# Later rows, a later turn and a later product for the third layernorm of a convolution and mixture kernel

## The diff under test

The two LN3 steps of PE, the centring product `tokens3(n - 3)` and the turn `channels(3, n - 4)`, both go behind the second tile of the experts (`between[1]`), in this order and ahead of the turn of the gates. Before, the product stood behind the first tile and the turn ahead of the first. ACT's `normalise3` moves from the end of unit n (for group n - 3) to the next unit (so it is written there for n - 4), behind the silus and the exponential. `squares(n - 1)` comes next, and only then the copy of LN3's turn, with `normalise(n - 1)`, `copy_gates` and `squares3(n - 3)` behind it. No instruction is added or removed; DVE, POOL and SP keep their lists.

```diff
--- before.py
+++ after.py
@@ -575,11 +575,11 @@
                     turn_logits(ROUTES_OF[ROUTE_SLOT[n - 1]][0])
                 if 2 <= n + 1 < UNITS:
                     hidden_routed(n + 1)
-                if 0 <= n - 4 < GROUPS:
-                    channels(3, n - 4)
                 between = {t: [] for t in range(TILES)}
                 if 0 <= n - 3 < GROUPS:
-                    between[0].append(lambda: tokens3(n - 3))
+                    between[1].append(lambda: tokens3(n - 3))
+                if 0 <= n - 4 < GROUPS:
+                    between[1].append(lambda: channels(3, n - 4))
                 if n - 1 in ROUTE_SLOT:
                     between[1].append(lambda: turn_gates(ROUTE_SLOT[n - 1]))
                 if n in TURN_SLOT:
@@ -839,9 +839,12 @@
                 if n - 1 in ROUTE_SLOT:
                     exponentials(ROUTE_SLOT[n - 1])
                 if 0 <= n - 4 < GROUPS:
+                    normalise3(n - 4)
+                if n:
+                    squares(n - 1)
+                if 0 <= n - 4 < GROUPS:
                     copy_channels(3, n - 4)
                 if n:
-                    squares(n - 1)
                     normalise(n - 1)
                 if n - 1 in ROUTE_SLOT:
                     copy_gates(ROUTE_SLOT[n - 1])
@@ -853,8 +856,6 @@
                     squares3(n - 3)
                 for k in TURN_SLOT.get(n, ()):
                     copy_channels(1, k)
-                if 0 <= n - 3 < GROUPS:
-                    normalise3(n - 3)
 
             for i in range(BLOCKS):
                 keep_filter(i)
```

## The computation

```python
x = _layernorm(x + _L0_attn_ref(x, t))       # causal convolution along the tokens, by FFT
x = _layernorm(x + _L0_ffn_ref(x, ...))      # shared SwiGLU + 8 experts, top 2 of a softmax
x = _layernorm(x + _L1_attn_ref(x, ...))     # convolution with a decaying complex exponential
x = _layernorm(x + _L1_ffn_ref(x, ...))      # the same kind of experts with other weights
```

## Baseline

| | us |
|---|---|
| median of 3 runs | 307.79 |
| lowest and highest run | 307.54, 309.17 |
| the profiled execution, device time | 307.22 |
| its span, first to last instruction | 305.4 |
| TensorE busy | 282.2 (92%) |
| VectorE busy | 233.5 (76%) |
| ScalarE busy | 156.7 (51%) |
| GpSimd busy | 145.4 (48%) |

### Its profile

How to read it: one execution, slowest core, us unless ns; L and a number is a source line. 1 busy time by engine, 2 the same in 40 slices (tenths; PEclk the granted TensorE clock), 3 DMA queues, 4 the chain that set the end, 5 groups by cost and what they waited for, 6 DMA issues and landing times.

```text
span 305.4 us, 5344 instructions
## 1 busy us (share of the span) xinstructions
PE 282.2 (92%) x1823; PEld 230.1 (75%) x1823; DVE 233.5 (76%) x533; ACT 156.7 (51%) x533; POOL 145.4 (48%) x219
## 2 busy tenths in 40 slices
PE   8599998898989969999999999999999989999993
PEld 7498876666667936878787786969696867878893
DVE  2798799968699986996598689968896963866810
ACT  0317474635554595754666476556637552722332
POOL 4767706962155280777258754775675310110112
PEclk9899999999999987999999999999999999999998
DMA  6993000000896300192039006700760393069202
GB/s 196 332 356 86 0 0 0 2 0 8 317 366 275 149 0 0 25 421 112 2 128 421 9 2 260 298 0 6 306 279 2 102 397 126 7 231 361 65 2 66
DMA packets 19259, 43.61 MB, mean 143 GB/s; under 512 B 1952, under 2 KB 14240, under 8 KB 15008
## 3 DMA queue, kind: packets, MB, share of 16 engines
q1 hardware_dynamic: 16224, 41.56, 36.7%
q10 hardware_dynamic: 2880, 1.71, 2.0%
q0 software_dynamic: 128, 0.00, 0.0%
HBM read 40.91 MB, written 2.36 MB: 142 GB/s over the span
## 4 chain that ended last, share of the span: by engine, by line
PE 34%; POOL 23%; DVE 18%; issue 14%; ACT 5%; DMA 3%; SPq 1%; POOLq 0%; ACTq 0%; DVEq 0%
PE ps L445 11%; PE ps L534 11%; DVE third L1381 4%; POOL second L1047 3%; POOL second L1042 3%; POOL second L1043 3%; DMA third<-in_fwd 3%; POOL second L1035 3%; POOL rs L1025 3%; POOL rs L1006 3%; PE ps L518 2%; POOL second L1036 2%; POOL ve L1021 2%; DVE stats L1268 2%; PE ps L509 2%
## 5 line engine op out<-in xcount | busy, mean ns | idle before, releaser
L534 PE MATMUL ps<-w_out,third 128*128 128x128 f32 x704 | 90.9, 276 | 1.3 <-DVE third L1381 1.0
L534 PEld LDWEIGHTS ps<-w_out,third 128*128 128x128 f32 x704 | 84.3, 192 | 2.6 <-DVE third L1381 2.5
L1381 DVE TENSOR_TENSOR third<-ps,first 128x512 f32<-128x512 f32 x80 | 49.2, 682 | 1.0 <-DMA first<-gates 0.8
L1002 POOL TENSOR_TENSOR ve<-ssq,eps 128x4 f32<-128x4 f32 x15 | 3.7, 247 | 74.4 <-ACT xy L759 74.4
L727 ACT ACTIVATE first<-ps 128x512 f32<-128x512 f32 x32 | 19.2, 599 | 28.1 <-PE ps L518 14.7
L767 ACT ACTIVATE xy<-ps,rs 128x128 f32<-128x128 f32 x60 | 17.1, 369 | 23.1 <-POOL rs L1006 23.1
L534 PE MATMUL ps<-w_out,second 128*128 128x128 f32 x192 | 26.7, 275 | 0.0
L530 PE MATMUL ps<-w_out,first 128*128 128x128 f32 x128 | 24.7, 275 | 0.0
L460 PEld LDWEIGHTS ps<-ident,xy 128*128 128x128 f32 x96 | 12.3, 150 | 15.8 <-issue 9.1
L534 PEld LDWEIGHTS ps<-w_out,second 128*128 128x128 f32 x192 | 24.0, 192 | 0.0
L1370 DVE TENSOR_TENSOR first<-ps,first 128x512 f32<-128x512 f32 x16 | 11.0, 690 | 16.2 <-PE ps L512 13.2
(11 more groups left out here) (284 smaller groups left out, 614.2 us busy)
## 6 DMA issues: line engine op xcount, KB each, us to landing
first<-gates SPq DMA_DIRECT2D x32, 1024.0 KB, 7.1
out<-xy SPq DMA_DIRECT2D x7, 256.0 KB, 4.5
third<-in_inv SPq DMA_DIRECT2D x1, 1536.0 KB, 12.2
xy<-in_L_attn_x SPq DMA_DIRECT2D x8, 128.0 KB, 7.8
xy<-in_L_attn_x ACTq DMA_DIRECT2D x8, 128.0 KB, 8.2
third<-in_fwd SPq DMA_DIRECT2D x2, 512.0 KB, 9.4
w_out<-in_L_ffn_w SPq DMA_DIRECT2D x2, 512.0 KB
third<-in_fwd ACTq DMA_DIRECT2D x1, 512.0 KB, 5.0
```

The lines of the kernel that those rows point to most:

```text
L534: last_ = mm(target[:, at], hs[(EXPERTS * n + e) % 16][:, at], w_out[l][:, 1 + e], start=False, stop=(e == EXPERTS - 1))
L1381: tt(hs[(EXPERTS * n + e) % 16], rows[:], wbc[n % 2][:, e], MUL).then_inc(scaled, 1)
```

## Forecast, written ahead of the run

TensorE was taken to bound the units, so its removed standstills count: 2.3 + 1.1 + 0.62 = 4.0 us off the 307.79 median gives 303.8 us, range 302.8 to 306.2.

## Timing with the edit

The edit saved 1.2% of the run time.

The changed kernel takes 304.18 us (median of 4 runs, 303.52 to 304.99) where the kernel before, run beside it, takes 307.67: a ratio of 0.988, with a 95% interval from 0.984 to 0.992. Timed again with the experiments it took 303.52 against 307.62, a ratio of 0.985 (0.981 to 0.988). The forecast was 303.8, in a range from 302.8 to 306.2.

A forecast was written before the change was run, and what follows sets the result against it.

The forecast's parts named there:

- Units 5, 7 and 9: PE's idle time before the routed hidden product L518 and its late weights go: 0.77 us each, 2.3 together.
- Unit 11: PE's wait before L518, with no LN2 turn to bridge the silu, goes: gain 1.10 us.
- Unit 3: The centring product, moved behind the second tile, no longer waits for POOL's turned state: gain 0.62 us.
- The load comes early: On ACT, the silu's table load follows LN3's squares without waiting for the gate product: 185.7 to 187.0, silu at 187.80.
- the no-change rival: The table load comes only with the gate product, so L518 starts 0.2 us later in four units: 308.0 us; 6%.
- The rival with a gap behind the load: Between load and silu lies as much again as the load, so L518 saves only 0.6 us: 305.2 us; 4%.
- The room for LN3's rows: In even units ACT's rows end at 179.81, the centring product stands at 181.28: 1.47 us left.
- The slower rival: PE's centring product waits for LN3's rows in units 4, 6, 8 and 10: 309.8 us if 3.0 late; 4%.
- The room for POOL's state: In units 5, 7 and 9 the product behind the second tile has 1.4 us to spare after POOL's turned state.
- What queues behind the copy on ACT: LN2's or LN4's rows come some 1.5 us later, the gates' copy 1.4 later, SP's gate transfers by as much.
- 1.3 us to spare for the gates in odd units: The gate halves for DVE would land at 190.2 and 192.7, leaving 1.3 us before DVE wants them.
- The cover that I had named: If DVE waits for gates, PE wants the scaled rows only in the next unit, 9 us after the scalings.

The follow-up runs named there:

- the run with the odd units alone: The changed kernel with the centring product back behind the first tile in odd units only: 306.76 us in one run, the kernel before 306.75.
- the run with all units: The changed kernel with the centring product back behind the first tile in every unit: 307.65 us, ratio 0.998 to the kernel before.

## Review

### Why the prediction was right

The sum was right, term by term. **Units 5, 7 and 9**: 0.77 forecast, 0.76 to 0.77 measured in each. **Unit 11**: 1.10 forecast, 1.12. **Unit 3**: 0.62 forecast, 0.64. Together 4.0 against 4.06. The median of the first runs fell by 3.5 and that of the second by 4.1; the stretch ahead of unit 3 alone differs by up to 2.9 between profiled executions (last section), so how near a single median comes to 303.8 is in part luck; the units' lengths are what bears the sum out.

**The load comes early.** This was the step on which the no-change rival hung. Counted from unit 7's first L509, the load starts 1.13 us ahead; I had worked out 1.04 (185.7 against 186.74). The early load in the kernel before shows the same step alone: the load need not wait for the gate product, and without it in the way L518's wait goes. The rival with a gap behind the load falls with 187.66 after 186.36 + 1.28, a distance of 0.02 us again, and with the changed kernel itself: its silu starts at 186.75, and a gap as long as the load would have held it until 187.12. The drain that the Trainium skill adds in "ScalarE: Activation LUTs", section "What ACT_TABLE_LOAD costs", shows in none of these rows.

**The room for LN3's rows** was given as 1.47 us in even units; it is 1.48 (178.75 to 180.23). The slower rival needed the rows 2.9 us later. The run with the rows 1.0 us later bears the room out, the one with the turn ahead of the experts the price of having none.

**The room for POOL's state** was given as 1.4 us in odd units; it is 1.46 (192.12 to 193.58 on the changed kernel's scale). That a product behind the first tile would wait some 0.5 us there was right, as the run with the odd units alone shows (0.68 with the late weights). The sum expected for the run with all units was wrong, though, 5.2 against the 3.6 of its units: I added two waits of which one covers the other, 2.0 us, and took 0.65 for the even units' loss, which is 0.75.

**What queues behind the copy on ACT** came as worked out. The gates' copy stands 2.44 us ahead of unit 7's first L509, as forecast (184.3 against 186.74). One margin was off. I had given DVE 1.3 us to spare for the gates in odd units, from transfers that land one behind the other. In unit 5 the second half was late:

```profile
165.92 2.48 DVE L1382 TENSOR_TENSOR third<-ps,first 128x512 f32<-128x512 f32 x4 [0.52 <-DMA first<-gates]
```

The transfers had been issued from 157.75, so that half came 8.2 us after the first issue, where the prediction's working gives 6.3 (184.99 to 191.3); how the four parts share the time was not tried. The cover that I had named behind this margin held: PE wants these rows a unit later, and unit 6 is 13.67 us as before.

### What to carry to other kernels

Where one engine is busy all the time but for a gap that comes back every second unit, the gap's length times its count is the gain to be had, and it comes only if every step that moves still has room in its new place. Work out for each what must be there first and when, in the new order, not the old. Room is not additive: a standstill at one place can be the cover of another, so single parts of a change, tried alone, can each give nothing while the whole pays. In these rows a table load did not wait for its activation's operand (184.56 against 186.75): put ACT's last work ahead of it somewhere else, or force it early with a one-column activation where the engine is idle.

### What the runs showed of the hardware that was not expected

From unit 3 on, units with the same steps repeat to 0.01 us from run to run and kernel to kernel, but for the one whose clock fell in the run with the turn ahead. The stretch ahead of unit 3 takes between 127.45 and 130.34 us in nine profiled executions in which its code is the same. Windows of the last part of that stretch, of the kernel with the early load, then of the changed kernel, then of the changed kernel again:

```profile
112.00:128.50 16.50, 12.88 (x83) 10.00 (x84) 12.61 (x43) 10.74 (x32) 8.15 (x7) 0.79 0.01 3
```

```profile
112.00:128.50 16.50, 13.48 (x99) 10.41 (x98) 14.36 (x45) 12.53 (x35) 9.99 (x9) 1.00 0.02 3
```

```profile
112.00:128.50 16.50, 14.65 (x97) 11.70 (x98) 12.73 (x42) 10.84 (x32) 7.35 (x7) 0.82 0.07 12
```

In the first the granted clock is 0.79 on the mean, so TensorE spent part of the window at its 1.2 GHz level, and unit 3 starts at 130.34. In the second it is 1.00, the 2.4 GHz level, and unit 3 starts at 128.88. In the third it is 0.82, and yet unit 3 starts at 127.76, the earliest of the three. So the clock of this window alone does not set the start; in the 28 us ahead of it the clock was 1.00, 0.94 and 0.99. In all three PE waits in this part for LN1's rows and their copies. What sets the whole stretch is not shown. The two profiled executions of the changed kernel, 303.52 and 302.39, are 1.13 apart, and 1.12 of that lies ahead of unit 3, where the change does nothing. A change in the units is read better from their lengths than from the median.
